# Graph attention scores: two row tiles scored side by side in the two row halves of TensorE, the query made in four quarters

### What does this kernel compute?

```python
def gat_layer(x, graph, W, b):
    h = x @ W
    s = jnp.einsum('bnd,bmd->bnm', h, h) * graph
    s = jnp.where(s == 0.0, NEG_INF, s)
    a = jax.nn.softmax(s, axis=2)
    return jnp.einsum('bnm,bmd->bnd', a, h) + b
heads = jax.vmap(lambda W, b: gat_layer(flow_x, graph, W, b))(Wh, bh)
...
x = jax.nn.leaky_relu(cat, negative_slope=0.01)
out = gat_layer(x, graph, W_out, b_out)
return jax.nn.leaky_relu(out, negative_slope=0.01)
```

### What does the change do?

The score of a step becomes one function for both tiles: the early tile (of the first 512 nodes) uses array rows 0 to 63, the late tile (of the last 512 nodes) rows 64 to 127, and both row halves of `x_t` hold all 1024 nodes. The tiles' numbering follows. The query of a head is made in four multiplications of 256 columns, each in a quarter of the array (64 rows by 64 columns); the copy out of PSUM is half as wide. `x_t` takes eight transposes in two banks instead of four in one, and GpSimd pairs all of the batch's nodes with themselves. For the output head the doubled sums go into `x_t` instead of `q`. VectorE multiplies both tiles of a step by the graph ahead of the maximum of the previous late tile. Sizes of `gram`, `x_t`, `q` and `paired` follow.

```diff
...
     def tile_of(t):
         p = t // 2
-        return p // STEPS_IN, 2 * (p % STEPS_IN) + (1 - t % 2)
+        return p // STEPS_IN, p % STEPS_IN + TPH * (t % 2)
 
     turn_uses, turn_places = [0, 0, 0], {}
 
@@ -167,7 +168,7 @@
         u, j = (p - 2) // STEPS_IN - 1, (p - 2) % STEPS_IN
         return (u, j) if kind(u) else (None, None)
 
-    take_banks(("x_t", 0), 1)
+    take_banks(("x_t", 0), 2)
     take_banks(("query", 0), 2)
     for p in range(END):
         if out_unit(p) is not None:
@@ -177,7 +178,7 @@
                 take_banks(("tile", t), 2)
         name, u = side_work(p)
         if name:
-            take_banks((name, u), 1 if name in ("x_t", "values") else 2)
+            take_banks((name, u), 1 if name == "values" else 2)
 
     with ExitStack() as local:
         def sb(name, shape, dt=F32):
@@ -191,11 +192,11 @@
         mix = local.enter_context(nc.psum_tensor("st_mix", [P, HALF], F32))
 
         head_w, out_w = sb("head_w", [P, HEADS, HID]), sb("out_w", [P, HEADS, C])
-        gram, head_b = sb("gram", [P, HEADS, P]), sb("head_b", [P, HEADS])
+        gram, head_b = sb("gram", [P, HEADS, C]), sb("head_b", [P, HEADS])
         bias = sb("bias", [P, C])
-        x_t = sb("x_t", [P, 2, HALF])
+        x_t = sb("x_t", [P, 2, N])
         sums = sb("sums", [P, 4, HALF])
-        q = sb("q", [P, 2, N])
+        q = sb("q", [P, 2, HALF])
         tiles = sb("tiles", [P, RING, N])
         floor_e = sb("floor_e", [P, 2, N], mybir.dt.bfloat16)
         floor_l = sb("floor_l", [P, 2, N], mybir.dt.bfloat16)
...
             def query(u):
-                xs = x_t[:, batch(u) % 2, :] if kind(u) == HEAD else sums[:, batch(u) % 4, :]
                 if kind(u) == HEAD:
-                    wait_taken(pe, "x_t", units.index((HEAD, batch(u), 0)), 0)
+                    for half in range(2):
+                        wait_taken(pe, "x_t", units.index((HEAD, batch(u), 0)), half)
                     pe.wait_ge(grams_in, 2)
+                    places = [bank_for("query", u, side) for side in range(2)]
+                    for half in range(2):
+                        for side in range(2):
+                            rows, (bank, full) = slice(side * C, (side + 1) * C), places[side]
+                            last = pe.matmul(bank[half * C:(half + 1) * C, 0:QUARTER], gram[rows, units[u][2], :],
+                                             x_t[rows, batch(u) % 2, at(0, 2 * half + side, QUARTER)],
+                                             start=True, stop=True)
+                            if half:
+                                last.then_inc(full, 1)
                 else:
                     wait_taken(pe, "out", units.index((HEAD, batch(u), HEADS - 1)), 0)
-                for half in range(2):
-                    rows = slice(half * C, (half + 1) * C)
-                    bank, full = bank_for("query", u, half)
-                    if kind(u) == HEAD:
-                        pe.matmul(bank, gram[rows, units[u][2], :], xs[rows, :], start=True, stop=True).then_inc(full, 1)
-                    else:
-                        pe.matmul(bank, k[f"dup{half}"][:, :], xs, start=True, stop=True).then_inc(full, 1)
+                    for half in range(2):
+                        bank, full = bank_for("query", u, half)
+                        pe.matmul(bank, k[f"dup{half}"][:, :], sums[:, batch(u) % 4, :], start=True, stop=True).then_inc(full, 1)
 
             def turn_x(u):
                 pe.wait_ge(paired_in, batch(u) + 1)
-                bank, full = bank_for("x_t", u, 0)
-                for t in range(TPH):
-                    last = pe.transpose(bank[:, at(0, t, P)], paired[:, t].rearrange("p a c -> p (a c)"), k["ident"][:, :])
-                last.then_inc(full, 1)
+                for half in range(2):
+                    bank, full = bank_for("x_t", u, half)
+                    for t in range(TPH):
+                        last = pe.transpose(bank[:, at(0, t, P)], paired[:, half * TPH + t].rearrange("p a c -> p (a c)"),
+                                            k["ident"][:, :])
+                    last.then_inc(full, 1)
 
             def turn_sums(u):
                 bank, full = bank_for("values", u, 0)
@@ -297,18 +305,20 @@
                     last = pe.transpose(bank[:, at(0, t, P)], sums[:, batch(u) % 4, at(0, t, P)], k["ident"][:, :])
                 last.then_inc(full, 1)
 
-            def score(t):
-                u, i = tile_of(t)
-                slot, n = t % 2, t // 2
-                xs = x_t[:, batch(u) % 2, :] if kind(u) == HEAD else sums[:, batch(u) % 4, :]
+            def score(p):
+                u, j = p // STEPS_IN, p % STEPS_IN
+                own = q[:, u % 2, at(0, j, P)] if kind(u) == HEAD else sums[:, batch(u) % 4, at(0, j, P)]
                 for half in range(2):
                     wait_taken(pe, "query", u, half)
-                wait_count(pe, taken[slot], n)
-                for half in range(2):
-                    rows = slice(half * C, (half + 1) * C)
-                    last = pe.matmul(S[:, slot, at(0, half, HALF)], q[rows, u % 2, at(0, i, P)], xs[rows, :],
-                                     start=True, stop=True)
-                last.then_inc(scored[slot], 1)
+                for side in range(2):
+                    wait_count(pe, taken[side], p)
+                for half in range(2):
+                    for side in range(2):
+                        rows = slice(side * C, (side + 1) * C)
+                        last = pe.matmul(S[:, side, at(0, half, HALF)], own[rows, :], x_t[rows, batch(u) % 2, at(0, half, HALF)],
+                                         start=True, stop=True)
+                        if half:
+                            last.then_inc(scored[side], 1)
 
             def turn_tile(t):
                 pe.wait_ge(exp_in, t + 1)
@@ -367,13 +377,12 @@
             for h in range(HEADS):
                 if h % 4 == 0:
                     pe.wait_ge(w_taken, h // 4 + 1)
-                last = pe.matmul(S[:, h // 4, HALF + (h % 4) * P:HALF + (h % 4 + 1) * P], wt[:, h, :], wt[:, h, :],
+                last = pe.matmul(S[:, h // 4, HALF + (h % 4) * C:HALF + (h % 4 + 1) * C], wt[:, h, :], wt[:, h, 0:C],
                                  start=True, stop=True)
                 if h % 4 == 3:
                     last.then_inc(grams_mm, 1)
             query(0)
-            score(late(0))
-            score(early(0))
+            score(0)
             for p in range(END):
                 u, part = mix_part(p)
                 if u is not None:
@@ -384,8 +393,7 @@
                     if 0 <= t < 2 * TOTAL:
                         turn_tile(t)
                 if p + 1 < TOTAL:
-                    score(late(p + 1))
-                    score(early(p + 1))
+                    score(p + 1)
                 name, u = side_work(p)
                 if name == "x_t":
                     turn_x(u)
@@ -465,15 +473,15 @@
             for g in range(2):
                 dve.wait_ge(grams_mm, g + 1)
                 dve.tensor_copy(gram[:, 4 * g:4 * g + 4, :],
-                                S[:, g, HALF:N].rearrange("p (h d) -> p h d", h=4)).then_inc(grams_in, 1)
+                                S[:, g, HALF:HALF + 4 * C].rearrange("p (h d) -> p h d", h=4)).then_inc(grams_in, 1)
             for p in range(END):
                 u, j = p // STEPS_IN, p % STEPS_IN
                 if p < TOTAL:
                     product(late(p))
+                if p < TOTAL:
+                    product(early(p))
                 if 1 <= p <= TOTAL:
                     maximum(late(p - 1))
-                if p < TOTAL:
-                    product(early(p))
                 if j == 3 and kind(u - 2) == OUTPUT:
                     take_output(u - 2)
                 if p < TOTAL:
@@ -507,11 +515,15 @@
             def take_query(u):
                 for half in range(2):
                     bank, free = wait_filled(act, "query", u, half)
-                    act.activation(q[:, u % 2, at(0, half, HALF)], bank, ACT.Copy).then_inc(free, 1)
+                    if kind(u) == HEAD:
+                        act.activation(q[:, u % 2, at(0, half, QUARTER)], bank[:, 0:QUARTER], ACT.Copy).then_inc(free, 1)
+                    else:
+                        act.activation(x_t[:, batch(u) % 2, at(0, half, HALF)], bank, ACT.Copy).then_inc(free, 1)
 
             def take_x(u):
-                bank, free = wait_filled(act, "x_t", u, 0)
-                act.activation(x_t[:, batch(u) % 2, :], bank, ACT.Copy).then_inc(free, 1)
+                for half in range(2):
+                    bank, free = wait_filled(act, "x_t", u, half)
+                    act.activation(x_t[:, batch(u) % 2, at(0, half, HALF)], bank, ACT.Copy).then_inc(free, 1)
 
             def take_values(u):
                 bank, free = wait_filled(act, "values", u, 0)
@@ -576,9 +588,8 @@
             def pair(b):
                 pool.wait_ge(x_in[b], 16)
```

(9 more changed lines are left out.)

### Where does the old version spend its time?

How to read it: one execution, slowest core, us unless ns; L and a number is a source line. 1 busy time by engine, 2 the same in 40 slices (tenths; PEclk the granted TensorE clock), 3 DMA queues, 4 the chain that set the end, 5 groups by cost and what they waited for, 6 DMA issues and landing times. The chain is left out here.

```text
span 2669.9 us, 37603 instructions
## 1 busy us (share of the span) xinstructions
PE 2573.9 (96%) x13467; PEld 1321.5 (49%) x13467; DVE 2092.7 (78%) x3200; ACT 1705.4 (64%) x3101; POOL 1411.2 (53%) x382
## 2 busy tenths in 40 slices
PE   7999999999999999999999999999899999999886
PEld 4454555555445455555545454545434445444554
DVE  7988888889889888898888989887373546457447
ACT  5777777777777777777777777776201134344556
POOL 6777777677677677767777777766410100000100
PEclk9999999999999999999999999999899999999888
DMA  4000000000000000000000000000100000000000
GB/s 111 9 13 13 9 9 9 13 9 9 13 9 9 13 9 9 9 13 13 9 13 13 9 13 9 13 9 1 28 1 1 1 1 5 3 2 5 5 5 13
DMA packets 106635, 30.48 MB, mean 11 GB/s; under 512 B 96150, under 2 KB 97238, under 8 KB 106454
## 3 DMA queue, kind: packets, MB, share of 16 engines
q1 hardware_dynamic: 106454, 28.08, 5.1%
HBM read 25.70 MB, written 2.36 MB: 11 GB/s over the span
## 5 line engine op out<-in xcount | busy, mean ns | idle before, releaser
L591 POOL TENSOR_SCALAR st_floor_l<-st_tiles 128x1024 bf16<-128x1024 f32 x288 | 1305.4, 4533 | 524.1 <-DVE st_tiles L409 524.1
L504 ACT ACTIVATE st_weights_t<-st_turn 128x512 f32<-128x512 f32 x1152 | 624.2, 598 | 424.9 <-PE st_turn L318 424.8
L409 DVE TENSOR_TENSOR st_tiles<-st_S,graph 128x1024 f32<-128x1024 f32 x576 | 703.4, 1221 | 165.2 <-PE st_S L309 163.1
L497 ACT ACTIVATE st_tiles<-st_tiles,st_neg_max 128x1024 f32<-128x1024 f32 x576 | 666.4, 1157 | 10.7 <-DVE st_neg_max L422 10.4
L318 PEld LDWEIGHTS st_turn<-ident,st_tiles 128*128 128x128 f32 x4608 | 492.7, 141 | 258.3 <-issue 129.6
L318 PE MATMUL st_turn<-ident,st_tiles 128*128 128x128 f32 x4608 | 579.4, 278 | 5.7 <-ACT st_tiles L497 4.6
L309 PE MATMUL st_S<-st_x_t,st_q 64*128 64x512 f32 x2048 | 510.1, 615 | 2.0 <-ACT st_q L510 1.2
L332 PE MATMUL st_mix<-st_weights_t,x_cur 128*64 128x512 f32 x2048 | 495.9, 605 | 0.0
L422 DVE CUSTOM_DVE_ANT_0 st_tiles<-st_tiles,st_floor_e 128x1024 f32<-128x1024 f32 x288 | 352.5, 1224 | 7.7
L422 DVE CUSTOM_DVE_ANT_0 st_tiles<-st_tiles,st_floor_l 128x1024 f32<-128x1024 f32 x288 | 351.2, 1219 | 0.0
L332 PEld LDWEIGHTS st_mix<-st_weights_t,x_cur 128*64 128x64 f32 x2048 | 124.2, 136 | 329.8 <-issue 326.5
(11 more groups left out here) (165 smaller groups left out, 2186.3 us busy)
## 6 DMA issues: line engine op xcount, KB each, us to landing
st_scale<-st_scratch SPq DMA_DIRECT2D x128, 128.0 KB, 3.5
graph<-in_adj SPq DMA_DIRECT2D x8, 512.0 KB, 9.0
x_cur<-in_x SPq DMA_DIRECT2D x8, 256.0 KB, 4.9
out<-x_cur SPq DMA_DIRECT2D x8, 256.0 KB, 2.6
la_w<-in_L_gnn_weight SPq DMA_DIRECT2D x6, 256.0 KB, 4.5
st_scratch<-st_row_inv SPq DMA_DIRECT2D x64, 4.0 KB
st_head_w<-in_L_gnn_Wh SPq DMA_DIRECT2D x2, 256.0 KB, 4.0
st_out_w<-in_L_gnn_W_out SPq DMA_DIRECT2D x1, 256.0 KB, 11.3
```

The costliest lines, as they stand in the source:

```text
L409: dve.tensor_tensor(tiles[:, t % RING, :], S[:, slot, :], k["graph"][:, i, :], ALU.mult).then_inc(taken[slot], 1)
L497: act.activation(tiles[:, t % RING, :], tiles[:, t % RING, :], ACT.Exp, bias=neg_max[:, u % 4, i:i + 1], scale=-1.0, accum_out=row_sum[:, ...
L504: act.activation(weights_t[:, u % 2, g * TPH:(g + 1) * TPH, at(0, i, P)], bank.rearrange("p (t n) -> p t n", t=TPH), ACT.Copy).then_inc(fr ...
L591: pool.tensor_scalar(floor_l[:, p % 2, :], tiles[:, late(p) % RING, :], 0.0, NEG_HEADS, ALU.is_equal, ALU.mult).then_inc(floor_l_in, 1)
```

### What were the times without the change?

| | |
|---|---|
| time, median of 3 (lowest to highest) | 2675.53 us (2672.97 to 2676.08) |
| the profiled execution: its time, its span | 2671.66 us, 2669.9 us |
| TensorE matmul busy | 2573.9 us (96%) |
| VectorE busy | 2092.7 us (78%) |
| ScalarE busy | 1705.4 us (64%) |
| GpSimd busy | 1411.2 us (53%) |
| granted TensorE clock, mean | 0.985 |

### What did the forecast say?

The prediction took TensorE to bound the kernel: 2675.5 us, less 25.5 for the query, plus 3.5 for extra transposes and 1.0 for VectorE's later start, gives 2654.5 us, range 2641 to 2671.

### What happened to the run time?

New time over old: 1.0091, so slower.

The changed kernel took 2697.44 us, median of four runs (2695.45 to 2700.23), against 2675.81 us for the kernel before in the same series: ratio 1.0091, 95% interval 1.0079 to 1.0104. It is slower by 0.9%. The profiled execution took 2695.45 us with a span of 2693.7 us, 23.8 us longer than before's.

The account below looks back on a forecast made before the run.

Parts of the forecast that it names:

- TensorE sets the pace: Where the change acts, TensorE was taken to bound the kernel: busy 1700.00 of 1700 us, VectorE 1517.07.
- The query in four quarters: Head query on TensorE: four 256-column multiplications running together, 0.37 to 0.42 us saved in each of 64, 24 to 27 us.
- The larger `x_t`: Seven later batches each transpose four more blocks on TensorE: half a microsecond each, 3.5 us added.
- That VectorE keeps up with the later start, 1 us allowed in all: VectorE's first product starts about 0.9 us later, the second ends about as before; later maximum and exponential cost 1 us.
- VectorE's 89% busy time as room: VectorE, busy 89% of the stretch, was expected to keep up with a pace 0.1 us per step quicker.
- The strongest way to the other side: Quarters run only two at a time, query keeps 0.87 us; extra transposes and 0.1 us bank wait per query: about 2685 us.

### Why was the prediction wrong?

The forecast was 2654.5 us; measured were 2697.44. Point by point:

- **TensorE sets the pace.** Right for the kernel before, busy 1700.00 of 1700 us in the stretch from 100 to 1800 us. The change ended that: 1680.05 us.
- **The query in four quarters.** The forecast had all four quarters run together and 0.37 to 0.42 us saved in each query. Right in kind, too large in size: 0.25 us were saved, 15.0 us over the 61 queries of the steady stream, where 25.5 were forecast. The four quarters do run together: of the query's eight instructions four have started within 0.1 us and the other four 0.25 us later. The query now takes 0.60 us from its start to the mixing behind it (931.68 to 932.28), against 0.96 before (918.47 to 919.43), 0.36 us less. But it starts 1.92 us after the score, where it started 1.82 us after it before, so that 0.10 us is given back. The score itself is not longer: the way back of a head, which has the score's shape in both kernels, still starts 1.82 us after it (936.09 to 937.91). The weight loads show the same: before, the query's first load ran 0.43 us ahead of its multiplication; now both start together. The Trainium skill, "TensorEngine Tiling (Array Packing)", Key Properties, says that changing the tiling mode, not just the tile, drains TensorE; the trace agrees, since score and query had the same shape before (64 rows by 128 columns) and differ now, at 0.10 us for the switch.
- **The larger `x_t`.** Four more transposed blocks were forecast to cost half a microsecond in each of seven batches; measured 0.43.
- **That VectorE keeps up with the later start, 1 us allowed in all: the step that failed.** The forecast saw that the joint score delays VectorE's first product by about 0.9 us (measured 0.88). It followed that delay to the next score, where it found 1.05 us of room, and to the late tile's maximum and exponential, for which it allowed 1 us over the whole stream. The room was there: in the changed kernel no wait of a score for VectorE is recorded in the stretch from 100 to 1800 us. It did not follow the delay to VectorE's later duties in the step. One of them, the addition of a head's share to the sums, frees the PSUM bank that the early tile's transposes need, and before the change it was done about 0.2 us ahead of them. **This is the main cause of the slowdown:** the addition now ends 6.76 instead of 6.31 us after the step's score began, and TensorE's step grows from 6.59 to 7.04 us once in each of 64 heads, 28.8 us. With that addition moved ahead of one instruction (VectorE's floor of the early tile), and nothing else, the changed kernel took 2668.38 us, 0.2% less than the kernel before. And the kernel before, with VectorE made to wait for both tiles' scores and to do both products ahead of the maximum, took 32.3 us longer, with the same wait of TensorE for the addition.
- **VectorE's 89% busy time as room.** The forecast took the share of busy time for a sign that VectorE would keep up. That is a misreading: VectorE was busy less after the change, 1478.69 us in the same stretch against 1517.07, and still held TensorE up. What counted was when one 0.7 us instruction ended, not how full the engine was.
- **The strongest way to the other side.** About 2685 us, from quarters that run only two at a time and a bank wait of 0.1 us per query. The quarters run four at a time. A bank wait did come, but at another bank, that of `out`, and it cost 0.45 us per head.
- **Small terms.** The step that takes an output head's result lost 0.35 us six times, not foreseen, and in it TensorE waits for VectorE as well (0.18 us recorded, behind the multiplication that takes that result out of PSUM). The 4.0 us later start of the profiled execution was mostly a granted clock of 0.59 between 16 and 20 us, at which the first score took 3.48 us instead of 1.99, so mostly at the lower level of 1.2 GHz and not at 2.4 GHz. TensorE had been idle for more than half of the first 16 us (6.62 us busy); but with the graph's tiles loaded in another order it was busy no longer (6.67 us) and kept the full clock, so why the clock was lower in that one execution stays open. The changed kernel with the addition moved, at full clock, began its first mixing 0.3 us later than the kernel before.

The rest closes as well: for the kernel with the addition moved, -15.0 for the query, +3.0 for `x_t`, +1.8 at the output heads, +0.9 at the end and +0.3 at the start give -9.0 us, and that kernel's profiled span was 8.0 us under the one before (its median 4.2 us). So even without the wait the change is worth far less than the 21 us forecast, as the query's saving was put too high.

### What carries over to other kernels?

When a change makes an engine's step start later, list everything that the engine does in that step and, for each, who waits for it and with how much room; the first consumer is often not the tightest. A duty that frees a buffer is worth trying earlier in the engine's order, as far as its own input allows: here one move past one instruction took the kernel from 0.9% above the kernel before to 0.2% below it. And count what a block in the array costs on the way in, not only its own length: here the query's new tile shape cost 0.10 us of switch against 0.36 us gained.

### What did the runs show of the hardware that was not expected?

GpSimd's floor of the late tile, the same instruction on 128 by 1024 elements, took 4533 ns on average in the kernel before and 3681 ns in the changed one. The profile's times of GpSimd are rough, but the two values come back in other kernels. In one, the kernel before had VectorE wait for both tiles' scores and do both products ahead of the maximum; in the other, the changed kernel had VectorE do the maximum between the two products, as the kernel before does. The groups of that instruction on the profile's page (columns: line, engine, operation, tiles and shapes, count, busy us, mean ns, idle before and releaser), first of the former, then of the latter:

```profile
L592 POOL TENSOR_SCALAR st_floor_l<-st_tiles 128x1024 bf16<-128x1024 f32 x288 | 1060.2, 3681 | 795.0 <-DVE st_tiles L410 795.0
```

```profile
L602 POOL TENSOR_SCALAR st_floor_l<-st_tiles 128x1024 bf16<-128x1024 f32 x288 | 1305.8, 4534 | 572.8 <-DVE st_tiles L417 572.8
```

So it follows VectorE's order and not the tile numbering or the sizes. What VectorE runs at the same time differs between the two orders; which instruction of it goes with the longer floor was not tried. No wait for this floor is recorded in any of these kernels.
